# Keeping the Strassen sums of the next block in memory, product 1 on top of minus product 5, and weight conversion on 16 bit tiles

### What does this kernel compute?

```python
x = x + attn(layernorm(x))      # attn(v) = block(layernorm(v)) + v
#   z, gate = split(xn @ W_in.T);  D = 2048, inner 4096
#   o = z * sigmoid(clip(z)) * softmax(-dt) * silu(clip(gate));  o @ W_out.T
x = x + ffn(layernorm(x))
#   W = (wq - 128) * scale[:, None];  hidden 5632
#   ffn(v) = qlinear(silu(qlinear(v, gate)) * qlinear(v, up), down)
```

### What was edited?

Second layer: for the blocks 1 to 3 the seven sums are made one half earlier, during the gate/up duos of half 1, in the two tiles `tb` (`ln2_keep`), and written to a new tensor in memory, `xc_s`; during the last down duos eight loads of 7 x 512 columns bring them into `xc` (`ln2_load`). Mean and variance of the next block are both taken in half 0, closer together. In a duo, the output of product 5 is copied by ScalarE with its sign turned into the bank of product 1, and product 1 is added onto it; VectorE's addition of products 5 and 2 is gone and product 3 waits for nothing. The order of the first down duo of each half, which is split at its last slice, is changed. First layer: each int32 tile is converted by ScalarE to 16 bits, out of three integer buffers instead of four, and all five sums are made of 16 bit tiles; the multiplication of z by its sigmoid is put earlier in VectorE's list.

```diff
...
+    xc_s = nc.dram_tensor("xc_s", [NS, 8, 128, 7 * HT], BF16, kind="Internal")
...
-        tb = [sb(f"tb{i}", [128, T], F32) for i in range(2)]
+        tbb = sb("tbb", [128, 2 * T], F32)
+        tb = [tbb[:, 0:T], tbb[:, T:2 * T]]
...
-        qb = [ar[:, QB + i * 2816:QB + (i + 1) * 2816].bitcast(I32) for i in range(4)]
+        qb = [ar[:, QB + i * 2816:QB + (i + 1) * 2816].bitcast(I32) for i in range(3)]
+        qa = [ar[:, QB + 8448 + i * 1408:QB + 8448 + (i + 1) * 1408] for i in range(2)]
...
+        def ln2_keep(s, t0, dt):
+
+            for k in range(8):
+                t = t0 + k * dt
+                hold = {}
+
+                def first(i, sl, ld, t_, k=k, hold=hold):
+                    hold["a"] = (sl, ld)
+                    return [f"xv{s}:{k}", f"xa{s}:{k}"], t_ + .5 * dt
+
+                def second(i, sl, ld, t_, k=k, hold=hold):
+                    tiles = [hold["a"], (sl, ld)]
+                    for n, (z, l) in enumerate(tiles):
+                        P.op("dve", t_ + n * .06 * dt, lambda E, z=z: E.tensor_tensor(xs[z][:, :], xs[z][:, :], mu[:, :], OP.subtract), [l])
+                        P.op("dve", t_ + (n * .06 + .03) * dt, lambda E, z=z: E.tensor_tensor(xs[z][:, :], xs[z][:, :], r1[:, :], OP.mult),
+                             [], f"xh{s}:{k + 8 * n}")
+                    a, b = xs[tiles[0][0]], xs[tiles[1][0]]
+                    x11, x12, x21, x22 = a[:, 0:HT], a[:, HT:T], b[:, 0:HT], b[:, HT:T]
+                    kept = [f"xcw{s}:{k - 1}"] if k else []
+                    P.op("act", t_ + .2 * dt, lambda E: E.activation(xq(2), x11, AF.Copy), [f"xh{s}:{k}"] + kept)
+                    P.op("act", t_ + .23 * dt, lambda E: E.activation(xq(5), x22, AF.Copy), [f"xh{s}:{k + 8}"], f"xa{s}:{k}")
+                    for n, (i, p, q, op_) in enumerate([(1, x11, x22, OP.add), (3, x12, x22, OP.subtract), (4, x21, x11, OP.subtract),
+                                                        (6, x11, x12, OP.add), (7, x21, x22, OP.add)]):
+                        P.op("dve", t_ + (.2 + n * .05) * dt, lambda E, i=i, p=p, q=q, op_=op_: E.tensor_tensor(xq(i), p, q, op_),
+                             kept, f"xv{s}:{k}" if n == 4 else None)
+                    P.op("pool", t_ + .5 * dt, lambda E: E.dma_start(xc_s[s, k], tbb[:, 0:7 * HT // 2].bitcast(BF16)),
+                         [f"xv{s}:{k}", f"xa{s}:{k}"], f"xcw{s}:{k}", f"xv{k % 2}")
+                    return [f"xv{s}:{k}", f"xa{s}:{k}"], t_ + .5 * dt
+                stream(t - .001, x2_s[s, k], [f"x2w{s}:{k}"], first)
+                stream(t, x2_s[s, k + 8], [f"x2w{s}:{k + 8}"], second)
+
+        def ln2_load(s, t, dt, w):
+            for k in range(8):
+                P.op("sp", t + k * dt, lambda E, k=k: E.dma_start(ar[:, k * 7 * HT:(k + 1) * 7 * HT], xc_s[s, k]),
+                     w + [f"xcw{s}:{k}"], f"xk{s}:{k}", f"xk{k}")
...
-            A = [qb[b][:, 0:n] for b in range(4)]
-            L = [f"cl{j}:{b}" for b in range(4)]
-            fr = ["c3", "c7", "c6", "c4"]
-            for b in range(4):
-                P.op("sp", t - .35 * dt + .01 * b, lambda E, b=b: E.dma_start(A[b], srcs[b]),
-                     [f"{fr[b]}:{j - 1}"] if j else [f"sl{g_}" for g_ in range(2 * NZ + 2 * ND - NQI, 2 * NZ + 2 * ND)], L[b], f"qb{b}")
-
-            def made(i, o, eng, tt, fn, waits):
-                P.op(eng, tt, lambda E: fn(E, qo[o][:, 0:n]), waits + o_uses[o], f"c{i}:{j}")
-                P.op("pool", tt + .5, lambda E: E.dma_start(dst_of(kind, a, g, i), qo[o][:, 0:n]), [f"c{i}:{j}"],
+            tiles = [qo[0], qa[0], qa[1], qo[1]]
+            A = [x[:, 0:n] for x in tiles]
+            name = ["c3", "c12", "c21", "c4"]
+
+            before = {0: ["c6"], 1: ["c7"], 2: ["c6"], 3: ["c2"]}
+            for m, b in enumerate([0, 3, 1, 2]):
+                N = 4 * j + m
+                tc = t + m * .25 * dt
+                lab = f"{name[b]}:{j}"
+                if N >= 3:
+                    w, tl = [q_labels[N - 3][0]], q_labels[N - 3][1] + .01
+                else:
+                    w, tl = [f"sl{g_}" for g_ in range(2 * NZ + 2 * ND - NQI, 2 * NZ + 2 * ND)], t - .5 * dt
+                P.op("sp", tl, lambda E, N=N, b=b: E.dma_start(qb[N % 3][:, 0:n], srcs[b]), w, f"cl{N}", f"qb{N % 3}")
+                q_labels.append((lab, tc))
+                w = [f"cl{N}", "m128"] + ([f"{x}:{j - 1}" for x in before[b]] if j else [])
+                if b in (0, 3):
+                    w += o_uses[b // 3]
+                P.op("act", tc, lambda E, N=N, b=b: E.activation(A[b], qb[N % 3][:, 0:n], AF.Identity, bias=m128[:, 0:1], scale=1.0),
+                     w, lab)
+                if b in (0, 3):
+                    i = 3 if b == 0 else 4
+                    P.op("pool", tc + .5, lambda E, i=i, b=b: E.dma_start(dst_of(kind, a, g, i), A[b]), [lab],
+                         stored(kind, a, g, i), f"qs{b // 3}")
+                    o_uses[b // 3] = [stored(kind, a, g, i)]
+            sums = [(1, 0, 3, OP.add, .3, ["c3", "c4"]), (5, 0, 1, OP.add, .55, ["c12"]), (7, 1, 3, OP.subtract, .62, []),
+                    (2, 2, 3, OP.add, .8, ["c21"]), (6, 2, 0, OP.subtract, .87, [])]
+            for i, p, q, op_, at, w in sums:
+                o = 2 + o_rot[0] % 3
+                o_rot[0] += 1
+                P.op("dve", t + at * dt, lambda E, o=o, p=p, q=q, op_=op_: E.tensor_tensor(qo[o][:, 0:n], A[p], A[q], op_),
+                     [f"{x}:{j}" for x in w] + o_uses[o], f"c{i}:{j}")
+                P.op("pool", t + at * dt + .5, lambda E, o=o, i=i: E.dma_start(dst_of(kind, a, g, i), qo[o][:, 0:n]), [f"c{i}:{j}"],
                      stored(kind, a, g, i), f"qs{o}")
                 o_uses[o] = [stored(kind, a, g, i)]
-
-            made(3, 0, "act", t, lambda E, o: E.activation(o, A[0], AF.Identity, bias=m128[:, 0:1], scale=1.0), [L[0], "m128"])
-            made(4, 1, "act", t + .05 * dt, lambda E, o: E.activation(o, A[3], AF.Identity, bias=m128[:, 0:1], scale=1.0), [L[3]])
-            a3, a4 = qo[0][:, 0:n], qo[1][:, 0:n]
-            sums = [(1, lambda E, o: E.tensor_tensor(o, a3, a4, OP.add), [f"c3:{j}", f"c4:{j}"]),
-                    (2, lambda E, o: E.scalar_tensor_tensor(o, A[2], -128.0, a4, OP.add, OP.add), [L[2]]),
-                    (5, lambda E, o: E.scalar_tensor_tensor(o, A[1], -128.0, a3, OP.add, OP.add), [L[1]]),
-                    (6, lambda E, o: E.scalar_tensor_tensor(o, A[2], -128.0, a3, OP.add, OP.subtract), []),
-                    (7, lambda E, o: E.scalar_tensor_tensor(o, A[1], -128.0, a4, OP.add, OP.subtract), [])]
-            for m, (i, fn, w) in enumerate(sums):
-                made(i, 2 + o_rot[0] % 3, "dve", t + (.12 + .1 * m) * dt, fn, w)
-                o_rot[0] += 1
-            o_uses[0].append(f"c6:{j}")
-            o_uses[1].append(f"c7:{j}")
...
-                P.op("dve", tg + .31 + hf * .1, lambda E, A=A, pzh=pzh, e=e: E.scalar_tensor_tensor(
+                P.op("dve", tz + 2.0 + hf * .1, lambda E, A=A, pzh=pzh, e=e: E.scalar_tensor_tensor(
                     A, pzh, dtw[:, e:e + 1], A, OP.mult, OP.mult), [f"sz{n}", "dtw"], f"zt{n}")
...
-                runs = ([(n, 0, nk - 1) for n in range(6)] + [(n, nk - 1, nk) for n in range(6)] + runs[6:])
+                four = (0, 1, 3, 4)
+                runs = ([(n, 0, nk - 1) for n in four] + [(n, nk - 1, nk) for n in four] + [(n, 0, nk) for n in (2, 5)] + runs[6:])
...
-                wait0 = {5: sets_[g][2], 2: [], 1: z_free[g], 3: [f"tt{tag}:{g}"], 4: [f"s2{tag}:{g}"],
+                wait0 = {5: sets_[g][2], 2: [], 1: [f"s5{tag}:{g}"], 3: [], 4: [f"s2{tag}:{g}"],
...
-                        start=i in (5, 2, 1) and k == 0, stop=k == nk - 1, skip_group_check=True),
+                        start=i in (5, 2) and k == 0, stop=k == nk - 1, skip_group_check=True),
...
+                P.op("act", te[g, 5] + .1, lambda E, z=Z[g], x=X[g]: E.activation(z, x, AF.Copy, scale=-1.0),
+                     [f"m{tag}:{g}:5"] + z_free[g], f"s5{tag}:{g}")
                 P.op("act", te[g, 2] + .1, lambda E, r=r, y=Y[g]: E.activation(r, y, AF.Copy),
                      [f"m{tag}:{g}:2"] + r_free[ri], f"s2{tag}:{g}")
-                P.op("dve", te[g, 2] + .35, lambda E, r=r, x=X[g]: E.tensor_tensor(r, x, r, OP.add),
-                     [f"s2{tag}:{g}", f"m{tag}:{g}:5"], f"tt{tag}:{g}")
                 P.op("dve", te[g, 1] + .2, lambda E, r=r, z=Z[g]: E.tensor_tensor(r, z, r, OP.subtract),
-                     [f"m{tag}:{g}:1"], f"rr{tag}:{g}")
+                     [f"m{tag}:{g}:1", f"s2{tag}:{g}"], f"rr{tag}:{g}")
                 z_free[g] = [f"rr{tag}:{g}"]
...
-                return [f"xa{s}:{k}" if i in (2, 5) else f"xv{s}:{k}"]
+                return [f"xk{s}:{k}"] if s else [f"xa{s}:{k}" if i in (2, 5) else f"xv{s}:{k}"]
...
-        def apply(s, t, dt, gates, zdone):
-            xp_free[0] = list(gates)
-            xp_free[1] = list(gates)
```

(51 more changed lines are left out.)

### What did one profiled run look like?

The page is one execution under the profiler, slowest core; times in us unless marked ns, Lnnn a source line. Parts: engine busy times, 40 slices in busy tenths (PEclk is TensorE's granted clock), DMA queues, the critical chain, the costliest instruction groups (busy, mean ns, idle before and its releaser), DMA issues.

```text
span 6637.7 us, 81774 instructions; the slowest of 8 cores (6560.7 to 6637.7 us)
## 1 busy us (share of the span) xinstructions
PE 6015.7 (91%) x26594; PEld 2687.9 (40%) x27136; DVE 4058.4 (61%) x4786; ACT 1335.6 (20%) x1717; POOL 419.1 (6%) x783
## 2 busy tenths in 40 slices
PE   0698999989898989889999978999889999799999
PEld 0243444434343434334444433444334444344444
DVE  6878548875678658874454665546655456644343
ACT  1333222311222112320111211203101122011120
POOL 0000111111111111100000000000000000000000
PEclk6799999999899989999999999999988999899999
DMA  4876997679764998765557556575565664645746
GB/s 148 280 259 222 310 316 257 216 227 303 268 230 168 293 310 286 262 217 197 190 175 263 180 207 214 180 259 190 181 217 171 210 230 158 231 166 171 232 153 229
DMA packets 411061, 1489.82 MB, mean 224 GB/s; under 512 B 48688, under 2 KB 48784, under 8 KB 398224
## 3 DMA queue, kind: packets, MB, share of 16 engines
q1 hardware_dynamic: 326016, 1176.65, 54.7%
q0 software_dynamic: 84624, 307.89, 11.9%
HBM read 1178.69 MB, written 305.66 MB: 224 GB/s over the span
## 4 chain that ended last, share of the span: by engine, by line
PE 56%; DVE 24%; DMA 13%; issue 3%; ACT 2%; SPq 1%; DVEq 1%; POOL 0%; ACTq 0%; POOLq 0%
PE pp L613 42%; PE pp L232 13%; DMA ar<-wqu 2%; DMA ar<-wqg 2%; DVE gs L492 2%; DMA ar<-woutT 2%; DVE gs L488 2%; DMA wgu_s<-ar 2%; DVE gs L494 1%; DVE ar L496 1%; DMA gs<-x_s 1%; DVE xs L326 1%; DVE gs L485 1%; DVE ar L392 1%; DVE ac L332 1%
## 5 line engine op out<-in xcount | busy, mean ns | idle before, releaser
L613 PE MATMUL pp<-ar,wb 128*128 128x512 bf16 x14488 | 3258.2, 386 | 181.6 <-DVE gs L628 90.0
L232 PE MATMUL pp<-ar,wb 128*128 128x512 bf16 x12042 | 2728.0, 387 | 324.6 <-DVE gs L492 152.1
L613 PEld LDWEIGHTS pp<-ar,wb 128*128 128x128 bf16 x14784 | 1459.4, 99 | 1981.8 <-issue 344.7
L232 PEld LDWEIGHTS pp<-ar,wb 128*128 128x128 bf16 x12288 | 1215.4, 99 | 1839.6 <-issue 503.5
L626 ACT ACTIVATE gs<-pp 128x512 f32<-128x512 f32 x240 | 143.3, 597 | 1092.7 <-PE pp L613 1087.0
L628 DVE TENSOR_TENSOR gs<-pp,gs 128x512 f32<-128x512 f32 x240 | 166.0, 692 | 318.1 <-ACT gs L626 263.8
L707 DVE SCALAR_TENSOR_TENSOR xs<-pp,sdt,xs 128x512 f32<-128x512 f32 x256 | 192.1, 750 | 271.8 <-PE pp L613 262.1
L675 DVE TENSOR_TENSOR ar<-gs 128x512 bf16<-128x512 f32 x440 | 304.5, 692 | 46.8 <-DVE ar L675 0.9
L487 ACT ACTIVATE gs<-gs 128x512 f32<-128x512 f32 x256 | 161.3, 630 | 632.5 <-DVE gs L485 629.0
L655 DVE SCALAR_TENSOR_TENSOR gs<-pp,sut,gs 128x512 f32<-128x512 f32 x88 | 66.0, 751 | 317.9 <-PE pp L613 312.1
L490 ACT ACTIVATE gs<-gs 128x512 f32<-128x512 f32 x256 | 161.3, 630 | 413.8 <-DVE gs L488 411.0
(11 more groups left out here) (86 smaller groups left out, 3026.4 us busy)
## 6 DMA issues: line engine op xcount, KB each, us to landing
wb<-wgu_s SPq DMA_DIRECT2D x616, 512.0 KB, 3.9
wb<-wdn_s SPq DMA_DIRECT2D x448, 352.0 KB, 6.0
xs<-x SPq DMA_DIRECT2D x192, 512.0 KB, 9.8
wb<-win_s SPq DMA_DIRECT2D x192, 512.0 KB, 9.6
xs<-x_s SPq DMA_DIRECT2D x192, 512.0 KB, 5.5
wgu_s<-ar POOLq DMA_DIRECT2D x308, 256.0 KB, 6.1
ar<-winT SPq DMA_DIRECT2D x64, 1024.0 KB, 9.5
wb<-wout_s SPq DMA_DIRECT2D x96, 512.0 KB, 8.8
```

Of the source, the lines that this page charges most:

```text
L232: lambda E, ps=ps, hf=hf, g=g, j=j, k=k, a=done == 0, z=done == nk - 1: E.matmul(ps[:, hf * HT:(hf + 1) * HT], wb[g % NWB][:, j * 128:(j + ...
L613: P.op("pe", t, lambda E, bank=bank, sl=sl, off=off, k=k, i=i: E.matmul(bank, wb[sl % NWB][:, off + k * 128:off + (k + 1) * 128], moving(i ...
```

### How fast was the old version?

| what | value |
|---|---|
| time, median of 3 runs | 6590.56 us (6589.51 to 6714.08) |
| the profiled execution: its time, its span (core 0) | 6639.19 us, 6637.7 us |
| the eight cores in it | 6560.7 to 6637.7 us, mean granted clock 0.952 to 0.968 |
| TensorE busy | 6015.7 us, 91% |
| VectorE, ScalarE, GpSimd busy | 61%, 20%, 6% |
| 160 to 2650 us (first layer): TensorE busy, clock | 2248.0 of 2490 us, 0.94 to 0.95 |
| 4400 to 4600 us (gate/up duos): TensorE, VectorE, ScalarE busy | 198.5, 113.4, 43.8 of 200 us, clock 1.00 |
| 4600 to 5300 us (with the change of block): TensorE busy, clock | 643.8 of 700 us, 0.92 |
| 6200 to 6260 us (last block): TensorE busy, DMA | 59.7 of 60 us, DMA share 0.77 at 259 GB/s |

### What was expected?

The prediction took TensorE to bound both layers, with its idle time and lost clock to be gained: 6590 - 160 (second layer) - 75 (first layer) = 6355 us, range 6260 to 6480.

### Faster or slower?

Run time went down by 3.6%.

| | before | after |
|---|---|---|
| time, median of 3 runs | 6590.56 us (6589.51 to 6714.08) | 6361.46 us (6342.26 to 7308.29) |
| ratio | | 0.9639, 95% interval 0.9576 to 0.9701 |
| span of the profiled execution (slowest core) | 6637.7 us | 6340.3 us |
| mean granted clock of the eight cores | 0.952 to 0.968 | 0.974 to 0.989 |
| start of the second layer, mean of 8 cores | 3154 us | 3051 us |

The kernel is 3.6% faster; predicted were 6355 us, measured 6361.46. The last two lines of the table are worked out from the starts of the first and the last matmul of the second layer on every core.

A forecast was written before the change was run, and what follows sets the result against it.

The forecast's parts named there:

- 160 for the second layer: Second layer, changes of block: moving the sums beside gate/up duos gains 160 us, of 210 us lost, leaving 50 us of waits.
- 75 for the first: First layer: half of TensorE's 152.1 us wait for z's multiplication goes, 75 us, as VectorE does it a unit earlier.
- the 90.0 us of waits for L628: Second layer: TensorE's waits for VectorE's additions, 90.0 and 37.9 us, stand behind the next block's sums in the down duos.
- 56 and 84 us per change of block: Second layer: loss against 815.5 us of matmuls, from blocks of 871.2 and 899.9 us; 210 us estimated for three changes.
- 50 us of waits for DMA: Second layer, down duos: eight loads of 0.92 MB barely fit beside a 259 GB/s down stream; 50 us of waits left.
- The number of groups in the prediction: First layer, weight conversion: 72 groups, each 2.2 us less on VectorE, some 160 us of VectorE in all.
- The other side: Down-duo DMA saturates and ScalarE, blocked on integer loads, holds back sigmoids: only about 80 us gained, 6510 us; no own chance.

### Why was the prediction right?

The predicted sum, 6590 us less 160 for the second layer and 75 for the first, is 6355 us; measured were 6361.46. The main cause of the gain is that the normalised sums of the next block no longer stand in VectorE's fixed list during the last down duos of a block. With the sums kept in memory as the only change, and the mean, variance and inverse deviation moved ahead with them, the kernel took 0.9770 of the time before (0.9742 to 0.9798), 152 of 6590 us less, and a block of the second layer took 821 us instead of some 872. The new weight conversion alone gave 0.9916; product 1 on minus product 5 and z's earlier multiplication, each alone, gave 0.995 without an interval.

**What in that list cost the time.** The prediction had said that TensorE's waits stand behind the sums which VectorE makes there. The place was right for all but 31 of the 90.0 us of waits for L628, three times 10.4, which stood in a gate/up duo behind a chain of twelve VectorE operations (the inverse deviation). In the down duos the work itself was the smaller part. VectorE stood still in its list for inputs that had not landed, and the additions that free PSUM stood behind. The timelines of VectorE and, last two lines, of ScalarE in the kernel before:

```profile
4784.12 0.69 DVE L628 TENSOR_TENSOR gs<-pp,gs 128x512 f32<-128x512 f32 x1 [1.59 <-ACT gs L626]
4797.32 1.23 DVE L382 TENSOR_TENSOR gs<-gs,mu 128x1024 f32<-128x1024 f32 x1 [12.51 <-DMA gs<-x_s]
4798.65 1.23 DVE L384 TENSOR_TENSOR gs<-gs,r 128x1024 f32<-128x1024 f32 x1
...
4802.64 3.88 DVE L392 TENSOR_TENSOR ar<-gs 128x512 bf16<-128x512 f32 x5
4806.61 0.69 DVE L630 TENSOR_TENSOR gs<-pp,gs 128x512 f32<-128x512 f32 x1
...
4809.12 0.69 DVE L628 TENSOR_TENSOR gs<-pp,gs 128x512 f32<-128x512 f32 x1
...
4800.02 0.63 ACT L388 ACTIVATE ar<-gs 128x512 bf16<-128x512 f32 x1 [16.15 <-DVE gs L384]
...
4803.40 0.60 ACT L626 ACTIVATE gs<-pp 128x512 f32<-128x512 f32 x1
```

After 12.51 us of waiting come 9.2 us of sums, then L630, and only at 4809.12 us the addition L628 that product 3 waits for; TensorE went on at 4810.07 us, having been idle for 5.69. ScalarE was held up in the same way: its copy L388 of the sums waited 16.15 us for VectorE, and the copy L626 that the second L628 needs stood behind it. Over the second layer the waits of VectorE for these inputs were

```profile
DVE gs L382 <- DMA gs<-x_s: 96.0, 13, 13.0
...
DVE tb L382 <- DMA tb<-x_s: 23.8, 3, 8.5
```

119.8 us, 40 per change of block. With the same loads put into other tiles, and VectorE summing scratch without waiting for them, the kernel took 0.9835 (0.9800 to 0.9871): 109 us of the 152 came back with all of the work still in place; the other 43 are the work, the chain and the traffic together. From the other side: with the kept sums and the 67 us of work put back in the same places, without loads, a block took 835 us, 14 more than without; a chain of twelve operations before a gate/up duo added another 15 per change of block. That leaves 67 us for the waits. The two ways do not give the same split, and the second is the weaker one, for its kernel makes the kept sums beside the gate/up duos as well, so that the chain may cost more there. Without the loads at all the ratio was 0.9814 (0.9779 to 0.9850), which can't be told from the loads put aside: the traffic was not the main cost. The Trainium skill, "PSUM — Partial Sum Buffer", section "Engine vs sequencer instructions", says that ScalarE's and VectorE's queues are strict FIFO. The rows above agree: L630 needs product 1 of the first output, whose matmuls were done by 4787.87 us, when TensorE stopped, and it starts at 4806.61 us, right after the last sum; L626 starts right after ScalarE's copies of the sum.

**Why the inputs were late.** The trace shows something that no experiment took apart. The two tiles `gs` were free once the sums before had been made, and SyncE issued the next load into them 31 us later:

```profile
4751.82 3.87 DVE L392 TENSOR_TENSOR ar<-gs 128x512 bf16<-128x512 f32 x5
...
4787.04 1.12 SPq L380 DMA_DIRECT2D gs<-x_s  x2
```

The kernel before places each load 6 us ahead of its sum in the planned times (`t - 6`), while a load took 8.2 us in the median from issue to landing, 3.4 to 11.6. SyncE too works through a fixed list, and issued the reloads 15 to 32 us after their tiles were free. So the same sums in the same places, with their loads put 10 or 20 us earlier in SyncE's list, might have brought much of the 109 us without any new tensor in memory. That was not tried.

**The size of the loss.** The prediction had put the matmuls of a block at 815.5 us, from 392 matmul records in 86.49 us, and so the loss at 56 and 84 us per change of block, 210 us for three. Two errors in it nearly cancelled. First, 2% of the matmul records are missing on that core: the same stretch has 400 matmuls on another core, a block needs 798.0 us (399.02/1848 us each), and each change of block costs 17.5 us more than reckoned. Second, the period of 899.9 us, and with it the estimate for the third change, held some 27 us of lowered clock between 4900 and 5100 us, behind the change of block, which four of the eight cores of that same execution do not have. On those, the cores 2 to 5, the second layer took 3419 us, so the loss was 3419 - 4 x 798.0 = 227 us. On core 0 it was 3449.2 - 3192.0 = 257 us, and after the change 3271.9 - 3192.0 = 80.

**What was left over.** The prediction had left 50 us of waits for DMA in the fuller down duos. The waits for down weights fell from 37.5 to 13.0 us; it does fit: in the down duos from 4580 to 4710 us, with the loads of the kept sums in them, the DMA moved 309 GB/s at a share of 0.91 and TensorE was busy for 124.9 of 130 us. The rest was larger than 50 us all the same, 80, with the 36.6 us wait for ScalarE's copy in it. Loss and rest were both put too low, and that they gave 210 - 50 = 160 us is in part luck: with 227 and 80 it is 147, and the kept sums alone were measured at 152.

**Product 1 on minus product 5.** The prediction had given it no term. Alone it made the kernel 0.5% faster (two executions, no interval); VectorE still waited 96.6 and 14.7 us for inputs, and TensorE's wait moved to ScalarE's copy (79.0 us). Everything without it took 0.960 in one execution, with blocks of 820.4 and 818.5 us against 825.5 and 825.7 with it. Beside the kept sums it brings nothing that can be seen, and may cost some 5 us per change of block.

**The first layer.** The prediction had taken half of the 152.1 us wait for z's multiplication, 75 us. The wait went to 65.2 us, and the second layer started 103 us earlier (mean of 8 cores), so the term was too low. On core 0, where the start came 120 us earlier, 72 us of it are idle time (324.6 to 252.1 us) and 50 are matmuls at a higher granted clock (busy time 2728.0 to 2677.5 us at the same 12,042 records; from 160 to 2650 us the clock rose from 0.94 to 0.97), which the term had left out. Which of the idle gaps had lowered the clock was not tried. The conversion alone brought the start from about 3158 us (mean of four kernels with the old first layer) to 3101, 57 us, ratio 0.9916 (0.9887 to 0.9945). The earlier multiplication alone brought it to 3136, 22 us, with a wait of 116.6 to 121.0 us; its one timed execution was 33 us faster. The number of groups in the prediction was a fifth too high, 72 for 60 (the profile has 300 sums, five to a group); VectorE's busy time outside the dropped L628 fell by 305.6 - 166.0 = 139.6 us, not 160. The sum over the profiles of both layers is larger than the 229 us between the medians, whose interval (0.9576 to 0.9701) stands for a gain of 197 to 279 us; so the closeness of 6355 to 6361.46 says little about each term.

**The other side.** The prediction had named saturated DMA and ScalarE blocked on integer loads as the way to 6510 us. ScalarE did wait for them (104.5 us for `wqu`, 87.8 for `wqg` from 1000 to 2650 us), but TensorE's waits for z's multiplication fell all the same.

### What carries over to other kernels?

When an engine off the bottleneck holds the bottleneck up, look not only at what it does but at what it waits for ahead of the operation that matters: in a fixed list an operation whose input has not landed blocks everything behind it, and here that cost more than the work. Then look at when that input's load was issued, and against how long such a load takes to land. Make such side work in a stretch where nothing urgent follows it, with its inputs loaded well ahead; the round trip through memory (22 MB more written, 22 MB more read) cost less than the waits. Before working out a rate from a timeline row, count its instructions against the program; before taking a loss from one period, compare the same stretch on the other cores.

### What I had not expected of the hardware

- On core 0 of both profiles, before and after, 542 of 27,136 matmul records are missing (26,594 left): the same stretch of 399.02 us reads as 1811 or 1848 matmuls. Durations are unharmed, rates are 2% off.
- 67 us of extra VectorE work in the 133 us of four down duos (616 matmuls of 0.2159 us) cost TensorE only 14 us, while 40 us of waiting for inputs in the same list cost up to 36 (109 us over three changes).
- In one execution four of eight cores ran some 200 us of the second layer at a granted clock of 0.79 to 0.90 with TensorE busy 92 to 100% of the time, the four others the same stretch at 1.00. What lowered it is open.
- The two changes of the first layer together brought the start of the second 107 us forward, more than 57 and 22 apart. Why was not tried.
